# Another order of the routing pieces inside a merged attention and routing stage

**Profile.** The page is one execution under the profiler, slowest core; times in us unless marked ns, Lnnn a source line. Parts: engine busy times, 40 slices in busy tenths (PEclk is TensorE's granted clock), DMA queues, the critical chain, the costliest instruction groups (busy, mean ns, idle before and its releaser), DMA issues.

```text
span 848.0 us, 18596 instructions
## 1 busy us (share of the span) xinstructions
PE 631.0 (74%) x4431; PEld 537.2 (63%) x4432; DVE 468.8 (55%) x1677; ACT 440.5 (52%) x1590; POOL 387.8 (46%) x530
## 2 busy tenths in 40 slices
PE   3888830079999997087999938788888741799994
PEld 2566730079999997033455527777777741799993
DVE  4588761047777776799114542455555434255562
ACT  2566621059988996044523235455555520466662
POOL 4067777747888888564100000013233244266663
PEclk9856555579999999578999966899899875799997
DMA  6611112123333331664101156012233043333330
GB/s 240 204 42 53 55 55 80 51 68 93 94 91 88 90 92 54 221 191 152 44 1 43 44 163 197 28 50 77 89 95 118 33 149 108 94 109 104 100 99 9
DMA packets 71805, 79.94 MB, mean 94 GB/s; under 512 B 11844, under 2 KB 57800, under 8 KB 71492
## 3 DMA queue, kind: packets, MB, share of 16 engines
q1 hardware_dynamic: 61044, 55.95, 22.3%
q0 software_dynamic: 10704, 23.33, 8.2%
HBM read 43.36 MB, written 36.34 MB: 94 GB/s over the span
## 4 chain that ended last, share of the span: by engine, by line
PE 34%; DVE 13%; issue 5%; DMA 2%; ACT 2%; POOL 2%; SPq 1%; DVEq 0%; POOLq 0%; ACTq 0%
PE ps L1233 10%; PE ps L1071 5%; PE ps L1087 5%; DVE gu_y L1650 3%; PE ps L1158 2%; DVE stat L1299 2%; PE ps L1160 1%; PE ps L1260 1%; PE ps L1192 1%; PE ps L1193 1%; POOL out L630 1%; PE ps L1243 1%; DVE H L1596 1%; PE ps L1165 1%; DVE X L1576 1%
## 5 line engine op out<-in xcount | busy, mean ns | idle before, releaser
L1071 PE MATMUL ps<-xT,uT 128*128 128x128 f32 x1288 | 174.6, 279 | 0.4
L1071 PEld LDWEIGHTS ps<-xT,uT 128*128 128x128 f32 x1288 | 159.6, 195 | 3.1 <-issue 2.5
L626 POOL DMA_INDIRECT expert_results<-O,dest x105 | 106.1, 1011 | 32.8 <-issue 28.1
L1233 PE MATMUL ps<-gu_y,gram_dn 128*128 128x98 f32 x512 | 83.3, 340 | 23.4 <-DVE gu_y L1650 23.3
L1233 PEld LDWEIGHTS ps<-gu_y,gram_dn 128*128 128x128 f32 x512 | 81.0, 253 | 26.4 <-issue 26.1
L1063 PE MATMUL ps<-ident,XB 128*128 128x128 f32 x161 | 45.1, 280 | 69.8 <-DMA XB<-expert_slots 69.8
L600 POOL DMA_INDIRECT expert_slots<-pads,pos x12 | 13.0, 1086 | 172.4 <-DVE pos L1413 169.3
L1515 DVE SCALAR_TENSOR_TENSOR hid<-ps,uT,gate 128x128 f32<-128x128 f32 x210 | 63.9, 346 | 49.5 <-ACT gate L773 48.4
L756 ACT ACTIVATE xT<-ps 128x128 f32<-128x128 f32 x161 | 45.6, 283 | 75.1 <-PE ps L1063 63.3
L779 ACT ACTIVATE hid<-ps,uT 128x128 f32<-128x128 f32 x224 | 64.0, 369 | 34.5 <-PE ps L1071 34.5
L589 POOL DMA_INDIRECT expert_slots<-travel,pos x56 | 53.8, 961 | 49.4 <-DVE pos L1413 32.7
(11 more groups left out here) (275 smaller groups left out, 1308.7 us busy)
## 6 DMA issues: line engine op xcount, KB each, us to landing
XB<-expert_slots SPq DMA_DIRECT2D x56, 130.0 KB
XB<-expert_slots SPq DMA_DIRECT2D x105, 66.0 KB
travel<-expert_results SPq DMA_DIRECT2D x14, 448.0 KB, 4.5
tokens<-X SPq DMA_DIRECT2D x7, 448.0 KB, 5.4
travel<-attention_x SPq DMA_DIRECT2D x32, 98.0 KB
travel<-attention_xf SPq DMA_DIRECT2D x32, 98.0 KB
gu_y<-in_wtab SPq DMA_DIRECT2D x1, 3088.0 KB, 16.6
X<-in_x SPq DMA_DIRECT2D x1, 2688.0 KB, 9.1
```

The costliest lines, as they stand in the source:

```text
L626: po.indirect_dma_start(out=results, out_offset=bass.IndirectOffsetOnAxis(ap=dest[u][:, 0:1], axis=0), in_=O[u % OUT_SLOTS][:, :], in_offs ...
L1071: ins = mm(ps[2 + u % 4][:, c * BLK:(c + 1) * BLK], WB[u % W_SLOTS][:, c * P:(c + 1) * P], xT[u % 2][:, :], start=True, stop=True)
L1233: ins = mm(ps[4][:, at * NPIX:(at + 2) * NPIX], gram[u][:, 4 * b + 2 * k + i, :], xs_cols[u][:, cols:cols + 2 * NPIX], start=k == 0, stop= ...
```

**Starting point.**

| what | value |
|---|---|
| median of 3 runs | 849.4 us |
| the profiled execution's own time | 849.73 us |
| its span | 848.0 us |
| mean granted TensorE clock | 0.829 |
| PE busy | 631.0 us (74%) |
| DVE busy | 468.8 us (55%) |
| ACT busy | 440.5 us (52%) |
| POOL busy | 387.8 us (46%) |
| chain that ended last: PE, DVE, issue | 34%, 13%, 5% |

**Computes.**

```python
xm = _cbr(cat, w5)                      # features, 128 channels x 49 pixels per image
xf = xm.reshape(b, c, h * w)
a1 = _attn(xf)                          # relu(a @ a.T) / (column sums + eps), a = normalised rows
x_5 = jnp.einsum('bcd,bdn->bcn', a1, xf)
a2 = _attn(x_0.reshape(b, c, h * w))
x_6 = jnp.einsum('bcd,bdn->bcn', a2, xf)
x = x + _cbr(x_0 + x_5 + x_6, w6)       # 1x1 convolution, relu, residual
...
t = t + _L1_ffn_ref(_ln_t(t), ...)      # logits -> softmax -> argmax of 8 experts -> its FFN * probability
```

**Patch.** On each engine the pieces of `step` get another order and other lags: what took a batch at lags 2, 3, 4 and 5 takes it at 3, 4, 5 or 6, and 7, and there are two more steps. On VectorE the scaling of the features comes first in the step and the residual last. On the load queue three residual slots are loaded ahead of the store of the sixth group of the first attention's normalised features (g = 5), and the fourth slot and the expert weight table after the attention rows of chunk 3; before, the table and then all four slots came ahead of chunk 2's rows.

```diff
-        STEPS = 2 * (BATCHES - 1) + 6
+        STEPS = 2 * (BATCHES - 1) + 8
 # load queue
                     for c in range(2):
                         load_kind(c, c, 1)
+                    sp.wait_ge(s_saved, 16 * GROUPS)
+                    for k in range(ROW_SLOTS - 1):
+                        load_residual(k)
                 store(a1_d, g, g % 2, d_a1s, d_a1o)
             stored(d_a1o)
             for c in range(2):
                 load_kind(c, c, 0)
 
-            sp.wait_ge(d_cv, GROUPS)
-            table = gu_s[1].rearrange("p (e w) -> p e w", w=EXPERT_W[1])
-            sp.dma_start(table[:, :, 0:WCOL], ...).then_inc(s_wts3, 16)
-            sp.dma_start(table[:, :, WCOL:], ...).then_inc(s_wts3, 16)
-            sp.wait_ge(s_saved, 16 * GROUPS)
-            for k in range(ROW_SLOTS):
-                load_residual(k)
             for c in range(2, CHUNKS):
                 load_att(c)
+                if c == 3:
+                    load_residual(ROW_SLOTS - 1)
+                    table = gu_s[1].rearrange("p (e w) -> p e w", w=EXPERT_W[1])
+                    sp.dma_start(table[:, :, 0:WCOL], ...).then_inc(s_wts3, 16)
+                    sp.dma_start(table[:, :, WCOL:], ...).then_inc(s_wts3, 16)
                 if c % 2 == 0 and c // 2 - 1 >= ROW_SLOTS:
                     load_residual(c // 2 - 1)
 # ScalarE
             def step(c):
-                new, ready, turned_k, chosen = (batch_at(c, lag) for lag in (2, 3, 4, 5))
+                summed, scaled, turned_k, placed = (batch_at(c, lag) for lag in (3, 4, 5, 7))
                 if c < CHUNKS:
                     relu_bank(c, 0)
-                if chosen is not None:
-                    exponents(chosen)
+                    relu_bank(c, 1)
                 if turned_k is not None:
                     turned_tokens(turned_k, 1)
                 if c < CHUNKS:
-                    relu_bank(c, 1)
-                if ready is not None:
-                    normalise_tokens(ready)
-                if c < CHUNKS:
                     relu_bank(c, 2)
                     relu_bank(c, 3)
-                if ready is not None:
-                    turned_tokens(ready, 0)
-                if new is not None:
-                    deviations_of(new)
+                if summed is not None:
+                    deviations_of(summed)
+                if placed is not None:
+                    exponents(placed)
+                if scaled is not None:
+                    normalise_tokens(scaled)
+                    turned_tokens(scaled, 0)
 # TensorE
             def step(c):
-                ready, turned_k, chosen = (batch_at(c, lag) for lag in (3, 4, 5))
+                scaled, turned_k, placed = (batch_at(c, lag) for lag in (4, 5, 7))
                 if 1 <= c <= CHUNKS:
                     apply(c - 1)
+                if placed is not None:
+                    rank_tiles(1, placed, len(batch_tiles(placed)))
+                if scaled is not None:
+                    turn_tokens(scaled, 0)
+                if c + 1 < CHUNKS:
+                    gram_pair(c + 1, 0)
+                    gram_pair(c + 1, 1)
+                if 1 <= c <= CHUNKS:
+                    conv_tiles(c - 1)
+                if scaled is not None:
+                    turn_tokens(scaled, 1)
                 if turned_k is not None:
                     logits_of(turned_k)
-                if chosen is not None:
-                    rank_tiles(1, chosen, len(batch_tiles(chosen)))
-                if 1 <= c <= CHUNKS:
-                    conv_tiles(c - 1)
-                if c + 1 < CHUNKS:
-                    gram_pair(c + 1, 0)
-                if ready is not None:
-                    turn_tokens(ready, 0)
-                if c + 1 < CHUNKS:
-                    gram_pair(c + 1, 1)
-                if ready is not None:
-                    turn_tokens(ready, 1)
 # VectorE
             def step(c):
-                new, turned_k, chosen = (batch_at(c, lag) for lag in (2, 4, 5))
+                summed, turned_k, placed = (batch_at(c, lag) for lag in (3, 6, 7))
+                if c < CHUNKS:
+                    scale_features(c, c % 2)
                 if 1 <= c <= CHUNKS:
                     add_products(c - 1)
-                if chosen is not None:
-                    place_best(choice, 1, chosen, batch_tiles(chosen))
+                if summed is not None:
+                    scale_tokens(summed)
+                if placed is not None:
+                    place_best(choice, 1, placed, batch_tiles(placed))
+                if turned_k is not None:
+                    choose(turned_k)
                 if 1 <= c <= CHUNKS:
                     add_residual(c - 1)
-                if c < CHUNKS:
-                    scale_features(c, c % 2)
-                elif turned_k is not None:
-                    choose(turned_k)
-                if new is not None:
-                    scale_tokens(new)
-                if c < CHUNKS and turned_k is not None:
-                    choose(turned_k)
```

More of the change, by code:

```diff
@@ L517, in _ @@
                 load_kind(c, c, 0)
-            sp.wait_ge(d_cv, GROUPS)
-            table = gu_s[1].rearrange("p (e w) -> p e w", w=EXPERT_W[1])
-            sp.dma_start(table[:, :, 0:WCOL], wtab[1].rearrange("p (e w) -> p e w", w=WCOL)).then_inc(s_wts3, 16)
-            sp.dma_start(table[:, :, WCOL:], bdown[1].to_broadcast((P, E * C))
-                          .rearrange("p (e c) -> p e c", c=C)).then_inc(s_wts3, 16)
-            sp.wait_ge(s_saved, 16 * GROUPS)
-            for k in range(ROW_SLOTS):
-                load_residual(k)
             for c in range(2, CHUNKS):
                 load_att(c)
+                if c == 3:
+                    load_residual(ROW_SLOTS - 1)
+                    table = gu_s[1].rearrange("p (e w) -> p e w", w=EXPERT_W[1])
+                    sp.dma_start(table[:, :, 0:WCOL], wtab[1].rearrange("p (e w) -> p e w", w=WCOL)).then_inc(s_wts3, 16)
+                    sp.dma_start(table[:, :, WCOL:], bdown[1].to_broadcast((P, E * C))
+                                  .rearrange("p (e c) -> p e c", c=C)).then_inc(s_wts3, 16)
                 if c % 2 == 0 and c // 2 - 1 >= ROW_SLOTS:
```

**Outcome.** The edit saved 4.0% of the run time.

The changed kernel takes 816.6 us (median of 4 runs, 812.74 to 817.04) where the kernel before takes 849.67 us (4 runs): a ratio of 0.9601, 95% interval 0.9566 to 0.9635. The profiled execution took 816.18 us with a span of 814.4 us.

What follows compares the result with a forecast made beforehand. TensorE's work plus a little waiting was to bound each step pair: about 18 us instead of 21.1, 25 us over eight pairs, perhaps one or two more from the later table, 1 lost in the tail: 824 us, range 812 to 838.

Steps and rivals of the forecast that it cites:

- Step 1: In the merged stage, a loop through VectorE (residual, moments, scaling, then apply) sets the step: 3.8 us with only gram products.
- Step 2: In VectorE's step, scaling first and residual last lets the next apply find its features ready; TensorE runs nearly without gaps.
- Step 3: In the merged stage, a pair of steps costs about 18 us where it was 21.1; eight pairs give 25 us.
- Step 4: At the merged stage's first loads, the weight table no longer shares the queues, which may give one or two us.
- Step 5: In the tail, two more steps hold no new work for the last batch; 1 us is lost there.
- The way to the slower side: TensorE waits for ScalarE's normalisation, residuals for the scatter four batches back; tail grows 5 us: 855 us, chance 0.08 slower.

**Why the prediction was right in direction, and where its reason and its size were short.**

Predicted: 824 us, range 812 to 838, faster. Measured: 816.6 us against 849.67 (ratio 0.9566 to 0.9635).

**The main cause.** The loop over the 16 chunks went from 172.1 to 132.5 us, since the next chunk's apply product no longer waits, through the engines' program order, for the residual of the chunk before, nor its gram product for the convolution: TensorE's wait for the scaled features, 23.3 us before, is gone, and its idle time in the loop fell from 31.6 to 7.8 us. Three parts of the reordering are needed together; with any one of them left out most or all of the gain is lost: VectorE's scaling ahead of the residual (left out: 890.9 us; moved alone: 881.2 us), TensorE's convolution behind both gram products (left out: 846.8 us, 30 of the 33 us lost; moved alone it was not tried), and the later lags and places of the routing pieces (left out, and with the old loads: 862.5 us; moved alone: 857.5 us). Which of the later lags are needed was settled in part only: with the deviations placed behind three rectified banks of the next step, and the normalisation behind the fourth, it was 843.9 us.

**Step 1, that a loop through VectorE set the step: right.** Before, TensorE waited 23.3 us in 15 steps for the scaled features; after, no apply product waits for them, and in the step read the scaling starts 0.03 us after its last input instead of 2.2 us. What TensorE waits for most is now the routing after all: 4.9 us in five steps, in which the logits of a batch wait for VectorE to place the batch before, and the next apply product stands behind the logits.

**Step 2, that the scaling first on VectorE frees the apply product: this is the step that was short.** The prediction put the gain on VectorE's new order, and let the pieces of the other engines "take what an earlier step left", without the place of the convolution. With the scaling first alone the kernel took 881.2 us: VectorE then waits for the rectified sums before it adds the products, the convolution needs the products, and the next gram product stood behind the convolution. TensorE waited 51.4 us for the products in that kernel, against 7.7 before. With the convolution behind the gram products as well, TensorE's wait fell to 7.9 us, but ScalarE waited 52.5 us, up to 8.0 at a time, for the moments of a residual that now came late (38.0 before the change), while banks of the next chunk stood behind it in its order. The Trainium skill, "TensorE: Matmul & The Clock Gate", section "Architectural detail: the array is 16× 32×32, not 1× 128×128", states that ScalarE and VectorE are strict FIFO queues. The traces agree: with the deviations moved only from the end of a step to the start of the next, the same place in ScalarE's order, it still waited 53.1 us; with them behind three banks instead of ahead of the first it waited 0.5.

**Step 3, the size: the total came out within the range, with the gain of the loop too small.** The prediction took 3.1 us from each of eight pairs of steps, 25 us, by leaving TensorE's work in a pair as it was and taking away waiting. The six pairs after the first three steps went from 129.7 to 103.7 us, 4.3 a pair: 2.7 of it is waiting, near what was foreseen, and 1.6 is TensorE's work, 17.6 us a pair before and 16.0 after. The first three steps, which the sum counted like the others, went from 36.9 to 22.0 us: before, TensorE idled 7.5 us in them and two of their three apply products took 7 us; after, it does not idle there at all and two of three take 3.7 us. So the loop gave 39.5 us, of which 23.8 us is idle time of TensorE and 15.7 us is its work, nearly the same, done in less time; 11.0 of these lie in the apply products. Against that, the stage's start and the tail cost 1.3 and 1.2 us, and the unchanged code ahead of the stage ended 3.5 us later in this profile than in that of before: 33.6 us in the span. So the total lies 7 us from the forecast where the loop lies 14 us from it, and that is in part luck: the 3.5 us have nothing to do with the change, as TensorE's last product of that unchanged code started between 490.0 and 495.4 us over the profiles of all kernels here.

**Step 4, one or two microseconds from the later table: not settled.** The prediction allowed this for a weight table that no longer shares the queues with the stage's first loads. The kernel before with the new loads alone took 849.7 us (ratio 0.9967 to 1.0013), and the changed kernel with the old loads 819.4 us (0.9573 to 0.9691), which the intervals do not tell from 816.6. In the trace of an execution of 822.7 us the old loads hold up the second step of the new loop by 5.7 us, and the new ones the stage's start by 1.3 us. A load that nobody waited for in the slow loop is waited for in the fast one.

**Step 5, 1 us lost in the tail: right.** The last transposes and ranks of one batch moved there. From the last apply product to the end of the span it is 163.8 us, where it was 162.6 before.

**The way to the slower side.** TensorE, working in order, waiting for ScalarE's normalisation: 1.3 us in total, once. It can cost more: in the kernel of 843.9 us, where deviations, normalisation and transposes of a batch fall in one step, it was 25.5 us. Residuals late behind the scatter: no wait for a residual load in the loop.

**What to carry to other kernels.**

In a loop that is pipelined by hand over engines that each work in program order, follow for every piece what stands behind it on its own engine: a piece moved forward makes all behind it wait for its input, and can close a new ring through another engine. Here the same three moves gave 4% together, while the one that the profile pointed at cost 4% alone. A test of one move of such a set tells whether it is enough, so test each also by taking it out of the whole set; and before moving a piece to the next step, check that this is another place in its engine's order at all.

**What the runs showed of the hardware.**

TensorE's granted clock fell although it had hardly idled. In the pair of steps from 572.76 us after the change TensorE worked 15.22 of 16.14 us at a mean granted clock of 0.99, and its only wait was 0.92 us, just ahead of the last logits; yet the apply product behind them, at 588.90 us, took 6.87 us at a mean granted clock of 0.52, near the lower level of 1.2 GHz. The pair ahead had a wait of 0.9 us in the same place, and the apply product behind it took 3.65 us at 1.00, which is 2.4 GHz. Three more apply products of that loop took 5.27, 5.28 and 6.73 us. What sets this off was not tried. By an estimate from these rows, if all four had taken 3.65 us, the loop would be shorter by 24.15 - 4 x 3.65 = 9.6 us.

In these profiles more waiting goes with a lower clock. TensorE's busy time in the loop was 124.8 us beside 7.8 us of idle time after the change (mean granted clock 0.90), 140.4 beside 31.6 before (0.86), and 159.0 beside 51.0 with the scaling put back last (0.75), for nearly the same matmuls. If the one brings the other, a wait costs more than its own length; that was not tried apart.
